# A two-stage layer on 8 cores: gathered rows transposed by VectorE instead of by DMA, weight matrices laid out by partition, and the inverse transform's tiles moved between the shared expert's last tiles

**Profiler page.** One profiled execution on the slowest core, in us unless ns is written; L12 is line 12 of the kernel. 1 busy time (PEld: TensorE's weight loads), 2 busy tenths in 40 slices (PEclk: granted clock), 3 DMA queues, 4 the chain that ended last, 5 costly groups with the idle time before them and its releaser, 6 DMA issues.

```text
span 1704.1 us, 22524 instructions; the slowest of 8 cores (1672.3 to 1704.1 us)
## 1 busy us (share of the span) xinstructions
PE 1585.9 (93%) x7760; PEld 721.6 (42%) x7760; DVE 719.4 (42%) x1323; ACT 417.7 (25%) x521; POOL 609.1 (36%) x514
## 2 busy tenths in 40 slices
PE   5888999999999999999978999989999999999996
PEld 2334444444444444444433444434444444444442
DVE  3668677677777767667531111111111111111110
ACT  2343314141332414232101221212122121222221
POOL 4501222203030222201433544545455455545452
PEclk9899999999999999999889999999999999999998
DMA  9999996997959596968887899899999989899774
GB/s 256 261 144 125 106 173 98 158 140 116 168 93 181 78 160 98 154 95 194 182 205 129 125 163 214 148 186 169 183 200 171 212 152 216 155 197 189 128 124 75
DMA packets 267823, 269.25 MB, mean 158 GB/s; under 512 B 190976, under 2 KB 203392, under 8 KB 266816
## 3 DMA queue, kind: packets, MB, share of 16 engines
q0 software_dynamic: 81712, 131.25, 54.0%
q1 hardware_dynamic: 175632, 98.82, 29.5%
q10 hardware_dynamic: 10368, 37.75, 6.7%
HBM read 667.30 MB, written 122.55 MB: 463 GB/s over the span
## 4 chain that ended last, share of the span: by engine, by line
PE 66%; DMA 16%; DVE 6%; issue 5%; POOL 3%; SPq 2%; ACT 1%; another core or an unknown queue 1%; DVEq 0%; POOLq 0%; ACTq 0%
PE PA L515 12%; PE PB L515 10%; PE PC L497 10%; DMA RING<-wg,EVT 9%; PE PA L350 8%; PE PB L350 7%; PE PA L417 6%; PE PB L417 5%; DMA y<-RING 2%; PE PA L434 2%; PE PB L434 2%; DMA RING<-x 2%; DMA xs<-XLN,DEST 1%; DVE RING L695 1%; POOL y L1234 1%
## 5 line engine op out<-in xcount | busy, mean ns | idle before, releaser
L1097 DVE TENSOR_TENSOR XLNT<-SSB,PB 128x1024 bf16<-128x1024 bf16 x72 | 88.0, 1222 | 676.6 <-PE PB L515 676.6
L515 PE MATMUL PA<-RING,BIG 128*128 128x512 bf16 x1152 | 271.8, 391 | 44.8 <-DMA RING<-wg,EVT 33.6
L497 PE MATMUL PC<-RING,XLNT 128*128 128x512 bf16 x1152 | 262.1, 381 | 3.1 <-DMA RING<-wdn,EVT 3.1
L515 PE MATMUL PB<-RING,BIG 128*128 128x512 bf16 x1152 | 260.4, 379 | 0.1
L515 PEld LDWEIGHTS PA<-RING,BIG 128*128 128x128 bf16 x1152 | 113.3, 100 | 196.4 <-issue 74.8
L350 PE MATMUL PA<-XLNT,RING 128*128 128x512 bf16 x768 | 176.7, 384 | 9.6 <-DVE RING L698 5.8
L350 PE MATMUL PB<-XLNT,RING 128*128 128x512 bf16 x768 | 173.6, 379 | 0.0
L497 PEld LDWEIGHTS PC<-RING,XLNT 128*128 128x128 bf16 x1152 | 113.1, 98 | 140.5 <-issue 6.0
L515 PEld LDWEIGHTS PB<-RING,BIG 128*128 128x128 bf16 x1152 | 112.7, 98 | 136.3 <-issue 0.6
L623 ACT ACTIVATE SSB<-PA 128x1024 bf16<-128x1024 f32 x72 | 73.7, 1024 | 245.2 <-PE PA L515 192.3
L1225 POOL DMA_INDIRECT RING<-wu,EVT x72 | 72.0, 999 | 146.2 <-PE PB L515 111.2
(11 more groups left out here) (168 smaller groups left out, 1732.3 us busy)
## 6 DMA issues: line engine op xcount, KB each, us to landing
RING<-x SPq DMA_DIRECT2D x32, 512.0 KB, 16.3
wg<-ewg POOLq DMA_DIRECT2D x8, 2048.0 KB, 30.5
wu<-ewu POOLq DMA_DIRECT2D x8, 2048.0 KB, 50.6
wdn<-ewd POOLq DMA_DIRECT2D x8, 2048.0 KB, 39.6
y<-RING SPq DMA_DIRECT2D x32, 512.0 KB, 16.0
RING<-wg ACTq DMA_DIRECT2D x24, 512.0 KB
RING<-wu ACTq DMA_DIRECT2D x24, 512.0 KB
RING<-wdn ACTq DMA_DIRECT2D x24, 512.0 KB
```

Of the source, the lines that this page charges most:

```text
L497: t = pe.matmul(PC[:, dh * 512:(dh + 1) * 512], HGT[q % 2][:, k * 128:(k + 1) * 128], slot(q, DOWN + k * 1024 + dh * 512), start=(k == 0), ...
L515: t = pe.matmul(PAIR[which][:, h * 512:(h + 1) * 512], XGT[q % 2][:, k * 128:(k + 1) * 128], slot(q, (GATE, UP)[which] + k * 1024 + h * 51 ...
L1097: v.tensor_tensor(HG[q % 2], SSB[:, :], PAIR[1][:, :], OP.mult).then_inc(q_hu, 1)
```

**Starting point.**

| | before |
|---|---|
| times | 1699.99, 1710.76, 1866.86 us |
| profiled execution's own time | 1706.1 us |
| span of its slowest core (core 7; the fastest 1672.3) | 1704.1 us |
| PE busy over the span | 1585.9 us (93%) |
| DVE, ACT, POOL busy | 719.4, 417.7, 609.1 us |
| PE busy and granted clock, 0 to 42 us | 23.38 us, 0.92 |
| PE busy and granted clock, 42 to 84 us | 34.24 us, 0.84 |
| PE busy, 1150 to 1300 us; DMA share there | 145.13 of 150 us; 0.99 |
| PE busy, 1600 to 1704 us; DMA share there | 90.22 of 104 us; 0.66 |
| DVE busy, 1150 to 1300 us | 22.68 of 150 us |
| DMA packets under 512 B, of all | 190976 of 267823 |
| q0 software_dynamic: MB, share of 16 engines' span | 131.25, 54.0% |
| q1 hardware_dynamic: MB, share of 16 engines' span | 98.82, 29.5% |

**Computes.**

```python
# attention-like part: circular convolution along the width, with a running sum along the rows
n1 = layernorm(x)
q, k, v = n1 @ Wq.T, n1 @ Wk.T, n1 @ Wv.T            # each [4096, 1024]
mem = cumsum(fft(k) * fft(v), axis=rows)
x = x + ifft(mem * conj(fft(q))).real
# feed-forward part: one shared expert and the best 2 of 8 experts
n2 = layernorm(x)
shared = (silu(n2 @ sw_gate) * (n2 @ sw_up)) @ sw_down
gate = softmax(n2 @ gate_w); topw, topi = top_k(gate, 2); topw /= topw.sum()
routed = sum over the two experts e of topw * ((silu(n2 @ ew_gate[e]) * (n2 @ ew_up[e])) @ ew_down[e])
y = x + shared + routed
```

**Modification.** The diff does four things. From group 2 on, the gathered rows are transposed by VectorE (`turn`) in sixteen instructions of 32 partitions x 8 x 32 bf16, after the product of the group two before; only groups 0 and 1 are still transposed by DMA. The host hands over all matrices so that each partition's part is one contiguous stretch, and the DMAs that fetch or cast them are plain. The inverse of chunks 1 to 6 is done tile by tile after each `down` tile and goes to PC, not to PA and PB, and VectorE's `inv` follows each accumulation; `spectra` then waits for the accumulations, not for the inverse. Smaller parts: the start waits for CE alone and CO has a semaphore of its own; the small gate matrix is loaded later; the casts are issued four a chunk from chunk 1 on, the last in chunk 5; some of ScalarE's `sums` move; the load of expert 1's up matrix is issued at group 3.

```diff
-    d_cc = sem("d_cc")
+    d_ce = sem("d_ce")
+    d_co = sem("d_co")
+    q_xt = sem("q_xt")
...
+                            if i == 0 and half == 1 and k == 0:
+                                pe.wait_ge(d_co, 16)
...
+                elif c == 1:
+                    pe.wait_ge(dve_inv, 3 + p)
                 else:
-                    pe.wait_ge(dve_inv, (c - 1) * 4 + 3 + p)
+                    pe.wait_ge(dve_acc, (c - 2) * 4 + 3 + p)
...
+            if 1 <= c < 7:
+                if tt:
+                    pe.wait_ge(dve_inv, c * 4 + tt)
+                else:
+                    pe.wait_ge(dve_pos, c)
...
+            to = PC if 1 <= c < 7 else PAIR[tt % 2]
...
-        def inverse_and_transposes(c):
-            transpose1(c + 1, 0)
-            transpose1(c + 1, 1)
-            inverse(c, 0)
-            transpose1(c + 1, 2)
-            inverse(c, 1)
-            transpose1(c + 1, 3)
-            inverse(c, 2)
-            inverse(c, 3)
...
+            if 1 <= c < 7:
+                pe.wait_ge(dve_inv, c * 4 + 4)
...
-        pe.wait_ge(d_cc, 32)
+        pe.wait_ge(d_ce, 16)
...
             for tl in range(4):
                 down(c, tl)
-            if c < 6:
-                inverse_and_transposes(c + 1)
+                if c < 6 and tl == 2:
+                    transpose1(c + 2, 2)
+                if c < 6 and tl == 3:
+                    transpose1(c + 2, 3)
+                if c < 6:
+                    inverse(c + 1, tl)
+                if c < 6 and tl == 1:
+                    transpose1(c + 2, 0)
+                    transpose1(c + 2, 1)
...
         for q in range(NQ):
-            pe.wait_ge(d_xt[q % 2], 16 * (q // 2 + 1))
+            if q < 2:
+                pe.wait_ge(d_xt[q], 16)
+            else:
+                pe.wait_ge(q_xt, q - 1)
...
+                if c < 6:
+                    inv(c + 1, tl, tl + 1)
...
+        def turn(q):
+
+            rows = XG[q % 8][:, 0:1024].rearrange("p (k c) -> p k c", c=128)
+            cols = XGT[q % 2].rearrange("p (k s) -> p k s", s=128)
+            v.wait_ge(d_xg[q % 8], 16 * (q // 8 + 1))
+            for c in range(4):
+                for r in range(4):
+                    t = v.transpose(out=cols[c * 32:(c + 1) * 32, :, r * 32:(r + 1) * 32],
+                                    in_=rows[r * 32:(r + 1) * 32, :, c * 32:(c + 1) * 32])
+            t.then_inc(q_xt, 1)
...
             v.tensor_tensor(HG[q % 2], SSB[:, :], PAIR[1][:, :], OP.mult).then_inc(q_hu, 1)
             choose(q)
+            if q + 2 < NQ:
+                turn(q + 2)
...
-            out = (wg_d, wu_d, wdn_d)[r][e * 128:(e + 1) * 128, :]
-            p.dma_start(out=out.rearrange("p (k f) -> p k f", f=D),
-                        in_=ew_dr[r][e, :, :].rearrange("(k p) f -> p k f", p=128)
-                        ).then_inc((d_cast0, d_cast1, d_cast)[min(e, 2)], 16)
+            p.dma_start(out=(wg_d, wu_d, wdn_d)[r][e * 128:(e + 1) * 128, :],
+                        in_=ew_dr[r][e * 128:(e + 1) * 128, :]).then_inc((d_cast0, d_cast1, d_cast)[min(e, 2)], 16)
...
         for c in range(NCH):
             if c < 7:
                 rstd(1, c)
-            if c < 7:
-                cast(3 * c + 3)
+            if 1 <= c < 6:
+                cast(4 * c + 2)
             if c < 6:
+                cast(4 * c + 3)
                 rstd(0, c + 2)
             softmax(c)
-            if c < 7:
-                cast(3 * c + 4)
+            if c < 5:
+                cast(4 * c + 4)
             scatter(c)
             if c == 6:
                 rstd(1, 7)
-            if c < 7:
-                cast(3 * c + 5)
+            if c < 5:
+                cast(4 * c + 5)
...
-            sp.dma_start(out=WST[:, (j % 4) * 2048:(j % 4 + 1) * 2048].rearrange("p (r d) -> p r d", d=256),
-                         in_=w_dr[w][:, :].rearrange("(r p) (j d) -> j p r d", p=128, d=256)[k]
+            sp.dma_start(out=WST[:, (j % 4) * 2048:(j % 4 + 1) * 2048], in_=w_dr[w][k, :, :]
                          ).then_inc(d_wst[j % 4], 16)
...
         for q in range(NQ):
-            if 1 <= q < NQ - 1:
-                rows_turned(q + 1)
+            if q == 3:
+                for i in range(4, 8):
+                    sp.wait_ge(d_y[i], 48)
+                expert_in(1, UP, wu_d[128:256, :], d_rgu[1])
...
+def _columns(w):
+
+    w = np.asarray(w, dtype=np.float32).reshape(8, 128, 4, 256)
+    return np.ascontiguousarray(w.transpose(2, 1, 0, 3)).reshape(4, 128, 8 * 256)
+
+
+def _partitions(w):
+
+    w = np.asarray(w, dtype=np.float32)
+    f = w.shape[-1]
+    return np.ascontiguousarray(w.reshape(-1, 8, 128, f).transpose(0, 2, 1, 3)).reshape(-1, 8 * f)
```

More of the change, by code:

```diff
@@ L93, in _build @@
     y_d = nc.dram_tensor("y", [S + 128, D], F32, kind="ExternalOutput")
[L94 to L97, removed]
+    w_dr = [nc.dram_tensor(nm, [4, 128, 8 * 256], F32, kind="ExternalInput") for nm in ("wk", "wv", "wq")]
+    gw_d = nc.dram_tensor("gw", [128, 8 * NE], F32, kind="ExternalInput")
+    sw_dr = [nc.dram_tensor(nm, [128, 8 * D], F32, kind="ExternalInput") for nm in ("swg", "swu", "swd")]
+    ew_dr = [nc.dram_tensor(nm, [NE * 128, 8 * D], F32, kind="ExternalInput") for nm in ("ewg", "ewu", "ewd")]
     cst_d = {nm: nc.dram_tensor(nm, shp, dt, kind="ExternalInput") for nm, shp, dt in CONSTS}
@@ L358, in inverse @@
         def inverse(c, tt):
-            if tt >= 2:
+            if 1 <= c < 7:
[3 more added lines that the diff above has]
+                    pe.wait_ge(dve_pos, c)
+            elif tt >= 2:
                 pe.wait_ge(dve_inv, c * 4 + tt - 1)
@@ L362, in inverse @@
                 pe.wait_ge(act_sp, 11 + tt)
-            elif c < 7:
-                pe.wait_ge(dve_acc, (c - 1) * 4 + 3 + tt)
             else:
                 pe.wait_ge(dve_hu, 6 * 8 + 5 + tt)
+            to = PC if 1 <= c < 7 else PAIR[tt % 2]
             for half in range(2):
@@ L371, in inverse @@
                     s = half * 4 + k
-                    t = pe.matmul(PAIR[tt % 2][:, half * 512:(half + 1) * 512],
+                    t = pe.matmul(to[:, half * 512:(half + 1) * 512],
                                   VB[:, s * TC + tt * 128:s * TC + (tt + 1) * 128],
@@ L565, in sp @@
                     t2(c - 1, p - 3)
[L566 to L569, removed]
+                if c and p in (7, 8):
+                    sums(c, 0, 2 * p - 14)
+                if c == 0 and p in (8, 9):
+                    sums(0, 1, 2 * p - 16)
         def matrix(i):
@@ L581, in scalar @@
             matrix(i)
-            if i in (21, 22):
-                sums(0, 1, 2 * i - 42)
+            if i in (17, 19):
+                sums(0, 0, i - 17)
         sp(0, 8, 12)
@@ L686, in norms1, with inv @@
                                       RSTD[0][:, tt:tt + 1], OP.subtract, OP.mult), dve_n1, i + 1)
-        def inv(c):
-            for tt in range(4):
+        def inv(c, first, last):
+            for tt in range(first, last):
                 i = c * 4 + tt
@@ L692, in inv @@
                 after()
+                src = PC if 1 <= c < 7 else PAIR[tt % 2]
                 xa = xt(i).rearrange("p (a b) -> p a b", b=512)
-                e_ = PAIR[tt % 2][:, 0:512].unsqueeze(1).broadcast_to([128, 2, 512])
+                e_ = src[:, 0:512].unsqueeze(1).broadcast_to([128, 2, 512])
                 own(v.tensor_tensor(xa, xa, e_, OP.add))
                 after()
-                own(v.tensor_tensor(xt(i)[:, 0:512], xt(i)[:, 0:512], PAIR[tt % 2][:, 512:1024], OP.add))
-                event(v.tensor_tensor(xt(i)[:, 512:1024], xt(i)[:, 512:1024], PAIR[tt % 2][:, 512:1024],
+                own(v.tensor_tensor(xt(i)[:, 0:512], xt(i)[:, 0:512], src[:, 512:1024], OP.add))
+                event(v.tensor_tensor(xt(i)[:, 512:1024], xt(i)[:, 512:1024], src[:, 512:1024],
                                       OP.subtract), dve_inv, i + 1)
@@ L1006, in vector @@
         carry(0)
-        inv(0)
+        inv(0, 0, 4)
         stats2(0, 0, 4)
@@ L1046, in vector @@
                     if fm == 5:
-                        inv(7)
+                        inv(7, 0, 4)
                     if fm == 6:
@@ L1076, in vector @@
             if c < 6:
-                inv(c + 1)
                 stats2(c + 1, 0, 4)
@@ L1122, in cast @@
             e, r = n // 3, n % 3
-            out = (wg_d, wu_d, wdn_d)[r][e * 128:(e + 1) * 128, :]
-            p.dma_start(out=out.rearrange("p (k f) -> p k f", f=D),
-                        in_=ew_dr[r][e, :, :].rearrange("(k p) f -> p k f", p=128)
-                        ).then_inc((d_cast0, d_cast1, d_cast)[min(e, 2)], 16)
+            p.dma_start(out=(wg_d, wu_d, wdn_d)[r][e * 128:(e + 1) * 128, :],
+                        in_=ew_dr[r][e * 128:(e + 1) * 128, :]).then_inc((d_cast0, d_cast1, d_cast)[min(e, 2)], 16)
         def shared(r):
-            p.dma_start(out=SW[:, r * 8192:(r + 1) * 8192].rearrange("p (k f) -> p k f", f=D),
```

(41 more changed lines are left out.)

**After the run.** The kernel now needs 8.1% more time.

The changed kernel takes 1840.65 us (median of 4 runs, 1834.1 to 1845.15) against 1705.38 us of the kernel before in the same comparison: ratio 1.0815, 95% interval 1.0715 to 1.0915. It is 8% slower, and all eight cores are (1823.6 to 1840.0 us).

What follows compares the result with a forecast made beforehand. TensorE was taken as the bound, busy 1585.9 of 1704.1 us, so only idle time and clock losses could be won; the terms summed to about 52 us off 1706, giving 1654 us, 1615 to 1692 in 8 of 10 cases.

Steps and rivals of the forecast that it cites:

- the layout's term: At the kernel's start, contiguous weights land sooner; with a shorter first wait, 8 to 12 us gained.
- The new places of the casts: In the chunks, casts that end a chunk earlier may shorten the entry to the routed stage by some 3 us.
- The routed stage: With seventy transposing DMAs gone, most TensorE waits for the next group's gate matrix go: 25 to 30 us with restarts.
- VectorE's price: Per routed group, sixteen transposes of 0.3 to 0.4 us take 5 to 6.5 us; about 8 of 10.35 us in all.
- The rival that was named: Transposes cost 0.65 us or hold up GpSimd's descriptors; each group about 1 us longer, 1750 us; slower overall given 0.09.
- The moved inverse: In the chunks, waits for the inverse's last VectorE step go, since `down` stands between the inverses: 10 to 12 us.
- The start: The 13.4 us wait for CO shrinks to that for CE and first weights; contiguous weights land sooner: 8 to 12 us.

**Why the prediction was wrong.**

The forecast was 1654 us, a gain of 3%; the kernel took 1840.65 us. The sum's terms were waits of TensorE that would go; none was for what the new layout does to the kernel's other transfers.

- **The main cause is the layout of the expert matrices by partition.** It turned each cast (the copy of an expert matrix from f32 to bf16 in device memory, issued by GpSimd) from 1024 packets of 173 ns into 64 packets of 4.5 us on the DMA engines. SyncE's stores of y and loads of x share those engines and got through packet for packet with the casts: 27 packets a us before, 3.5 after. The x tile on the chain that ended last then landed in 45 us where it had taken 16 (24.6 for 16.3 in the median of all tiles), and TensorE waited 175 us in five waits at `spectra`. With the casts put back to the old layout and form, and everything else of the change kept, the kernel took 1687.39 us, 0.9918 of the kernel before (0.9869 to 0.9967). The Trainium skill, in "DMA: Bandwidth & Descriptors", section "Queues, rings and completion order", states that each DMA engine goes round the queues that have work and changes only at the end of a packet; the one-for-one counts agree with that.
- **The step that failed** is the layout's term. The prediction had it as "contiguous weights land sooner", part of a gain of 8 to 12 us at the start, and put its effect on the x and y transfers of the chunks at nothing; in its place the trace shows the 175 us of waits. The casts themselves took about 6.6 ms of the engines' time in either form, summed over the 24; what changed is how long each packet kept the others waiting.
- **The new places of the casts were counted as worth 3 us, and with the long packets they cost.** Two casts are now issued just ahead of the x loads. Long casts alone, in the kernel before with three a chunk, cost about 59 us (1746.62 us for 1687.82, one run); the changed kernel with three long casts a chunk took 1743.02 (one run), and with four at the new places 1840.65. With short packets four a chunk cost nothing that shows (the 0.9918 above). So the places multiply the harm and don't make it. The entry itself shortened about as forecast: from the start of the last `down` matmul to that of the first gate matmul 2.4 us passed before and 0.2 after, in the mean of the eight cores.
- **The routed stage: right in kind, too large.** Fewer waits for the next group's gate matrix were forecast, 25 to 30 us with their restarts. They fell from 33.6 to 18.6 us on the slowest cores, from 27.5 to 17.2 in the mean of all eight, and the stage from 792.7 to 778.4 us in the mean of four cores. Done alone in the kernel before, turning rows on VectorE moved the time by nothing that could be measured (ratio 1.0, 0.9956 to 1.0043). With these DMAs gone the DMA share from 1150 to 1300 us was still 0.93 for 0.99, and 24 of the waits were still there, now 0.8 us each in the mean: the relief was smaller than taken from the last 104 us of the kernel before, where the DMA share was 0.66.
- **VectorE's price: undersized by a quarter, and it did no harm.** 0.3 to 0.4 us for a transpose was forecast; it took 0.435, sixteen took 7.17 us, not 5 to 6.5. The group of 10.35 us still holds it: VectorE waited 148 us in all for the up matmuls, and no TensorE wait of the routed stage is put down to it. The rival that was named, transposes of 0.65 us or GpSimd held up by them, didn't happen; GpSimd's indirect loads took 0.99 to 1.03 us in the median beside the transposes as without them.
- **The moved inverse: right in kind, a little oversized.** The forecast was that 10 to 12 us of waits for its last VectorE step go. Of 16.7 us of such waits some 8 stay, now before the inverse in PC (4.3 us) and at the first and last inverse, so about 9 went.
- **The start: oversized.** 8 to 12 us was forecast. The first wait fell from 13.4 us (CO) to 9.9 us (CE), from 13.0 to 10.2 in the mean of all eight cores, but the waits for VectorE's sums of the later weights didn't fall (8.8 us before and 15.6 after on the slowest cores, 11.3 and 12.0 in the mean of all eight), and the three matrices were done some 4 us earlier (forward matmuls begun last at 107.9 us for 111.9). The DMA engines were as busy there as before (a share of 0.94 of the first 42 us, for 0.92).

Without the harm of the casts the forecast would still have been too good: by the ratio, the kernel with the old casts is about 14 us (6 to 22) below the kernel before, where the sum was 52. The terms as the traces show them, 14, 9, 4 and 2 us, come to some 29; why the timed runs show half of that stays open.

How VectorE's transposes fit into a group shows here, in the timeline of the changed kernel:

```profile
1412.41 1.22 DVE L1123 TENSOR_TENSOR XLNT<-SSB,PB 128x1024 bf16<-128x1024 bf16 x1 [2.33 <-PE PB L528]
1413.55 0.27 DVE L1102 TENSOR_SCALAR WSEL<-BIG,EXQ 128x1 f32<-128x1 f32 x1
1413.92 0.21 DVE L1104 TENSOR_SCALAR WSEL<-WSEL,BIG 128x1 f32<-128x1 f32 x1
1414.05 7.17 DVE L1113 STREAM_TRANSPOSE BIG<-BIG 32x256 bf16<-32x256 bf16 x16
...
1422.77 1.22 DVE L1123 TENSOR_TENSOR XLNT<-SSB,PB 128x1024 bf16<-128x1024 bf16 x1 [1.54 <-PE PB L528]
```

The transposes end 1.5 us before the next product is due, so nothing waits; by these lines, transposes longer by over a fifth would make the product late in every group (an estimate, not tested).

**What to carry to other kernels.**

A transfer's layout is also a choice of how long it holds a DMA engine at a time. Before bulk copies are made contiguous, look for a transfer on another queue that shares the engines and that something waits for: in these traces it got one packet through for each packet of the bulk copy, whether that took 173 ns or 4.5 us. Short packets cured it here; issuing long ones where no tile is awaited may do so too, but wasn't tried. And look at what stands behind a transfer in the waiting engine's program: here VectorE's statistics of one chunk's x tiles stood before the products of the chunk ahead of it, so a late tile stopped work that didn't need it. Whether moving the statistics behind the products would have hidden the late tiles wasn't tested.

**What the runs showed of the hardware.**

- A contiguous copy from memory to memory with a cast from f32 was carried out in packets of 64 KB read and 32 KB written, two partitions' stretches in one, 4.5 us each in the median; with rows of 4 KB read a packet took 173 ns in the median.
- The order of a copy's access pattern changes the number of its packets: 128 x 8 rows written partition by partition are 1024 packets, block by block 2048, half of them of 4 bytes. With the latter, four casts a chunk held GpSimd for 520 us in all before its cast instructions (before 34.7 us for the down matrices), and whatever stood behind them in its program waited as well. With rows of 2048 elements, again 2048 packets a cast but 1536 of them of 4 bytes, it was 913 us. What GpSimd waits for there isn't shown.
- A VectorE transpose of 32 partitions x 256 bf16 took 0.435 us, and sixteen in a row 7.17 us.
